# Two of the last products put behind the last projection, dummy activations that load function tables, and a last store in quarters

**Profiler page.** How to read it: one execution, slowest core, us unless ns; L and a number is a source line. 1 busy time by engine, 2 the same in 40 slices (tenths; PEclk the granted TensorE clock), 3 DMA queues, 4 the chain that set the end, 5 groups by cost and what they waited for, 6 DMA issues and landing times.

```text
span 1434.4 us, 20570 instructions; the slowest of 8 cores (1428.6 to 1434.4 us)
## 1 busy us (share of the span) xinstructions
PE 1371.7 (96%) x6930; PEld 638.1 (44%) x6930; DVE 712.1 (50%) x1230; ACT 447.1 (31%) x780; POOL 407.1 (28%) x254
## 2 busy tenths in 40 slices
PE   1899999999999999999999999999999999999996
PEld 1444444444444444444444444444444545444443
DVE  5566441562364266147336515623534665555554
ACT  3555523223232321323323232232222332323221
POOL 2006253635353444435353525345000000000000
PEclk9999999999999999999999999999999999999998
DMA  9922052535344444535352513231189134413102
GB/s 252 234 81 70 8 96 45 84 67 80 63 69 94 61 72 78 85 46 94 67 89 44 104 30 59 48 67 34 59 286 344 75 143 153 170 65 118 59 31 88
DMA packets 35189, 136.78 MB, mean 95 GB/s; under 512 B 4368, under 2 KB 12688, under 8 KB 28048
## 3 DMA queue, kind: packets, MB, share of 16 engines
q0 software_dynamic: 15264, 54.70, 24.2%
q1 hardware_dynamic: 19824, 80.77, 16.2%
HBM read 164.97 MB, written 37.75 MB: 141 GB/s over the span
## 4 chain that ended last, share of the span: by engine, by line
PE 87%; DVE 5%; issue 3%; ACT 2%; DMA 1%; POOL 0%; SPq 0%; DVEq 0%; ACTq 0%; POOLq 0%
PE ps L471 54%; PE ps L520 16%; PE ps L458 8%; PE ps L553 4%; PE ps L572 4%; DMA wat_s<-wat 1%; PE ps L533 1%; DVE mid L877 1%; DVE bst L744 1%; DVE tmp L865 1%; PE ps L441 1%; DVE mid L788 1%; PE ps L546 0%; DVE mid L781 0%; ACT xn L604 0%
## 5 line engine op out<-in xcount | busy, mean ns | idle before, releaser
L471 PE MATMUL ps<-xn,ring 128*128 128x512 bf16 x2240 | 506.3, 379 | 6.2 <-ACT tmp L660 5.5
L471 PE MATMUL ps<-tsum,ring 128*128 128x512 bf16 x1680 | 387.1, 380 | 2.9 <-POOL ring L387 2.5
L865 DVE TENSOR_TENSOR tmp<-tmp,ps 128x512 f32<-128x512 f32 x210 | 143.8, 685 | 436.8 <-PE ps L471 436.7
L471 PEld LDWEIGHTS ps<-xn,ring 128*128 128x128 bf16 x2240 | 218.0, 98 | 273.4 <-issue 12.5
L471 PEld LDWEIGHTS ps<-tsum,ring 128*128 128x128 bf16 x1680 | 164.6, 98 | 203.0 <-issue 7.3
L660 ACT ACTIVATE tmp<-ps 128x512 f32<-128x512 f32 x210 | 124.5, 596 | 371.0 <-PE ps L471 370.1
L379 POOL DMA_DIRECT2D ring<-wp x70 | 38.7, 555 | 476.7 <-PE ps L471 436.6
L458 PE MATMUL ps<-xn,ring 128*128 128x512 bf16 x640 | 142.4, 382 | 2.8 <-ACT xn L604 2.7
L877 DVE TENSOR_TENSOR mid<-mid,tmp 128x512 bf16<-128x512 bf16 x84 | 99.3, 1182 | 14.5 <-DVE tmp L865 14.5
L458 PEld LDWEIGHTS ps<-xn,ring 128*128 128x128 bf16 x640 | 62.3, 98 | 77.4 <-issue 6.7
L520 PE MATMUL ps<-xn 128*128 128x512 bf16 x384 | 86.5, 384 | 3.1 <-ACT ps L697 3.1
(11 more groups left out here) (104 smaller groups left out, 1009.4 us busy)
## 6 DMA issues: line engine op xcount, KB each, us to landing
ring<-wp POOLq DMA_DIRECT2D x80, 512.0 KB, 8.8
tsum<-x SPq DMA_DIRECT2D x16, 1024.0 KB, 12.2
ring<-x SPq DMA_DIRECT2D x10, 1024.0 KB, 5.2
out<-ring SPq DMA_DIRECT2D x10, 1024.0 KB, 3.9
gt<-mid SPq DMA_DIRECT2D x64, 128.0 KB, 2.8
wob<-wo POOLq DMA_DIRECT2D x16, 512.0 KB, 12.8
tmp<-x SPq DMA_DIRECT2D x6, 1024.0 KB, 14.9
xn<-wob SPq DMA_DIRECT2D x12, 512.0 KB, 15.1
```

The source lines that it names most:

```text
L471: mm = e.matmul(ps[bank][:, :], wpart(s, fixed[p])[:, k * 128:(k + 1) * 128], moving[p][h][:, k * 512:(k + 1) * 512], start=(first and k = ...
L865: e.tensor_tensor(dst, dst, ps[bank][:, :], ALU.add).then_inc(d_add, 1)
```

**Timings so far.**

| | before |
|---|---|
| time, median of 3 runs | 1435.12 us (1434.4 to 1436.21) |
| the profiled execution: time; span of the slowest core | 1436.0 us; 1434.4 us |
| TensorE (PE) busy | 1371.7 us, 96% |
| VectorE (DVE) busy | 712.1 us, 50% |
| ScalarE (ACT) busy | 447.1 us, 31% |
| GpSimd (POOL) busy | 407.1 us, 28% |
| granted TensorE clock, mean by core | 0.994 to 0.997 |

**Computes.**

```python
a = layernorm(x)                       # over the width
xn = a * rsqrt(mean(a*a) + eps) * rms_w
f = sigmoid(xn @ Wf.T + b_f)
z = (xn @ Wz.T) * sigmoid(xn @ Wzg.T)
h[t] = f[t] * h[t-1] + z[t]            # scan over the tokens
gated = silu(xn @ Wga.T) * (xn @ Wgb.T) * h
x = x + gated @ Wout.T + b_out + a     # layer 1
b = layernorm(x)
sc = b @ Wr.T                          # 32 scores, softmax, the top 2 kept
g = softmax(sc) * top2mask; g = g / (sum(g) + 1e-8)
out = x + (0.9 + 0.2 * (g @ sigmoid(attr @ Wa))) * sum_s g[s] * ((b @ U[s]) @ V[s])
```

**Change tried.** The steps N15, G14, V13, T15, H15, V14, G15 and V15 are taken out of the list and put behind the last W, in this order; before, V13 stood ahead of the last W, and G14 and V14 behind T15 and H15. The gated transposes get a second buffer. In the fast stage ScalarE applies a sigmoid or a silu to one column of ones ahead of the first copy of a block's first sigmoid or silu projection, and a logarithm ahead of the third stage. The store of chunk 15 becomes four, each behind its own V add.

```diff
--- before.py
+++ after.py
@@ -60,6 +60,9 @@
         last = at
         steps += [((at - 1, -1), ("N", c, 0)), ((at, 1), ("T", c, 0)), ((at + 1, 2), ("H", c, 0)),
                   ((at + 4, 3), ("G", c, 0)), ((at + 5, 4), ("V", c, 0))]
+    end = [("N", NC - 1), ("G", NC - 2), ("V", NC - 3), ("T", NC - 1), ("H", NC - 1), ("V", NC - 2), ("G", NC - 1), ("V", NC - 1)]
+    steps = [s for s in steps if s[1][:2] not in end]
+    steps += [((len(w) - 1, 1 + i), (kind, c, 0)) for i, (kind, c) in enumerate(end)]
     users = []
     for key, step in sorted(steps):
         if step[0] == "W":
@@ -130,6 +133,8 @@
     wab = sb("wab", [AD, 128], F32)
     awb = sb("awb", [128, NE], F32)
     h0 = sb("h0", [128, 1], BF16)
+    one = sb("one", [128, 1], F32)
+    table = sb("table", [128, 1], F32)
     bst = sb("bst", [128, 4 * 24], F32)
     mv = sb("mv", [128, NC * 2], F32)
     v2 = sb("v2", [128, NC * 2], F32)
@@ -196,7 +201,7 @@
     h2 = mid[:, 0:D]
     h2T = mid[:, D:2 * D]
     gu = [mid[:, 2 * D + i * ER:2 * D + (i + 1) * ER] for i in range(2)]
-    guT = mid[:, 2 * D + 2 * ER:2 * D + 3 * ER]
+    guT = [mid[:, 2 * D + (2 + i) * ER:2 * D + (3 + i) * ER] for i in range(2)]
     wbanks = (5, 1, 2, 0)
 
     l_id, l_wr = sem("l_id"), sem("l_wr")
@@ -245,6 +250,7 @@
             ring_users += [(kind, c, i) for i in range(ND)]
     ring_at = {u: i + 1 for i, u in enumerate(ring_users)}
     w_at = {u: i + 1 for i, u in enumerate(s for s in STEPS if s[0] == "W")}
+    v_at = {c: i for i, c in enumerate(c for kind, c, n in STEPS if kind == "V")}
     pre_at = {u[1:]: i + 1 for i, u in enumerate(s for s in STEPS if s[0] == "B")}
 
     def chain_at(c):
@@ -354,12 +360,18 @@
                     e.wait_ge(p_w, 32)
                     load_gt(3)
                 i = c % XSLOT
+                if c == NC - 1:
+                    for n in range(ND):
+                        w = slice(n * 512, (n + 1) * 512)
+                        e.wait_ge(d_ring, ring_at[("V", c, n)])
+                        e.dma_start(out=out_h[c * 128:(c + 1) * 128, w], in_=X[i][:, w]).then_inc(s_out[i], 16)
+                    break
                 e.wait_ge(d_ring, ring_at[("V", c, ND - 1)])
                 e.dma_start(out=out_h[c * 128:(c + 1) * 128, :], in_=X[i]).then_inc(s_out[i], 16)
                 if c + XSLOT < NC:
                     load_X(c + XSLOT)
             for i in range(XSLOT):
-                e.wait_ge(s_out[i], 16 * len(range(i, NC, XSLOT)))
+                e.wait_ge(s_out[i], 16 * (len(range(i, NC, XSLOT)) + (ND - 1 if i == (NC - 1) % XSLOT else 0)))
 
         @block.gpsimd
         def _(e):
@@ -569,7 +581,7 @@
                         bank = ps[wbanks[r % WB]]
                         e.wait_ge(d_ring, r - WB + 1)
                         for k in range(4):
-                            mm = e.matmul(bank[:, :], guT[:, k * 128:(k + 1) * 128],
+                            mm = e.matmul(bank[:, :], guT[c % 2][:, k * 128:(k + 1) * 128],
                                           v_sb[:, k * D + i * 512:k * D + (i + 1) * 512], start=(k == 0), stop=(k == 3))
                         mm.then_inc(p_v, 1)
                         r += 1
@@ -577,6 +589,14 @@
         @block.scalar
         def _(e):
             steps = 0
+
+            def load_table(function):
+
+                nonlocal steps
+                if steps:
+                    e.wait_ge(a_step, steps)
+                steps += 1
+                e.activation(table[:], one[:], function).then_inc(a_step, 1)
 
             def inverse_roots(c0, c1):
                 nonlocal steps
@@ -648,6 +668,7 @@
                 if more:
                     scaled_out(c + 3)
 
+            e.wait_ge(d_step, 1)
             for w, (M, pr, h) in enumerate(FAST):
                 bA = banks[w % 2][0]
                 s1, s5, s2 = part[w % 2]
@@ -669,6 +690,10 @@
                     gate(pr, m, t, src).then_inc(a_fn, 1)
 
                 last = pr in SCALAR_LAST
+                if pr == FF and h == 0:
+                    load_table(AF.Sigmoid)
+                elif pr == GA and h == 0:
+                    load_table(AF.Silu)
                 copy(0, 1, s1, 1)
                 if last:
                     finish(0, s1)
@@ -682,6 +707,7 @@
                     e.wait_ge(p_aw, 1)
                     e.activation(awb[:], ps[7][:, 0:NE], AF.Sigmoid).then_inc(a_aw, 1)
 
+            load_table(AF.Ln)
             for kind, c, n in STEPS:
                 if kind == "B":
                     r = ring_at[("W", c, n)] - 1
@@ -723,9 +749,9 @@
                     e.activation(pexp[:], sct[:], AF.Exp, bias=gv[:, 0:1], accum_out=gv[:, 1:2]).then_inc(a_exp, 1)
                 elif kind == "G":
                     e.wait_ge(p_g, c + 1)
-                    if c:
-                        e.wait_ge(p_v, 4 * c)
-                    e.activation(guT, psb[4][:, 0:ER], AF.Identity).then_inc(a_gt, 1)
+                    if c > 1:
+                        e.wait_ge(p_v, 4 * (v_at[c - 2] + 1))
+                    e.activation(guT[c % 2], psb[4][:, 0:ER], AF.Identity).then_inc(a_gt, 1)
 
         @block.vector
         def _(e):
@@ -799,6 +825,7 @@
                 else:
                     gated(m, t)
 
+            mark(e.memset(one[:], 1.0))
             mark(e.memset(wab[:], 1.0))
             mark(e.memset(h0[:], 0.0))
             mark(e.memset(top8[:], -1e30))
@@ -967,7 +994,7 @@
                 elif kind == "V":
                     for i in range(ND):
                         xs = x[:, i * 512:(i + 1) * 512]
-                        e.wait_ge(p_v, 4 * c + i + 1)
+                        e.wait_ge(p_v, 4 * v_at[c] + i + 1)
                         if i == 0:
                             e.wait_ge(a_h2, c + 1)
                         e.tensor_tensor(xs, xs, ps[wbanks[r % WB]][:, :], ALU.add).then_inc(d_ring, 1)
```

**Predicted.** TensorE, busy 96% of the span, sets the pace, so only its waits or lower-clock time can be won. 5.5 + 6.0 + 0.9 = 12.4 us gives 1422.7, put at 1423.6 us for small new waits, range 1419.5 to 1428.5.

**After the run.** Change in run time: -0.88%.

The kernel after takes 1423.01 us (median) against 1435.6 before; the ratio is 0.9912, 95% interval 0.9902 to 0.9923, a gain of 12.6 us. The forecast was 1423.6. One of the six runs of after, 1552.81 us, was in a slow state, with the four cores of one die at a granted clock of 0.91 to 0.92, and the ratio leaves it out.

What follows compares the result with a forecast made beforehand.

Steps and rivals of the forecast that it cites:

- the table loads: Fast products: two loads per block pair delay the second bank's copy; dummies remove all 5.5 us in 6 stalls.
- small new waits: No place named: allowance that puts the time at 1423.6 us instead of the 1422.7 of the sum.
- The end: After the last projection: V13 moved behind it, chunk 15's product with U ends near 1414.8 instead of 1420.8, 6.0 us.
- an earlier start of this projection: Last projection: starts near 1399.5 instead of 1402.98, so chunk 15's normalisation comes 3.5 us earlier while V13 runs.
- a clock that no longer falls: Chunk 15's product with U: back at 3.61 us, where it took 5.58 at a lower clock.
- chunk 15's product with U starts 4.0 us earlier: At the end: this product starts near 1411.2 instead of 1415.22.
- a wait for VectorE's copy behind V13's adds: At the end: V13's four adds (2.55 us) precede VectorE's copy of the transposes, put at 1410.6.
- The last store: End of the span: a quarter of the bytes lands about 0.9 us sooner, estimated from a whole store's 3.9 us.
- The forecast's danger: Dummies delay 14 blocks' first copies by 0.4 us or more, end stays at lower clock: 1440 us; slower 0.02, same 0.03.

**Why the prediction was right, and which of its terms were not.**

**The main cause is the table loads.** The forecast was 12.4 us less by the sum, and 1423.6 us as a time, with 0.9 kept back for small new waits; 1423.01 were measured, 12.6 less than before. The largest part is the dummy activations: with them alone on the kernel before, the fast stage lasted 851.1 us where it had lasted 859.0, and the kernel took 1428.2 us where it had taken 1435.4. ScalarE's load of 1.28 us had stood between VectorE's add and the copy that TensorE's fifth product waits for; ahead of the block's first copy ScalarE idles for 4.8 us even behind the dummy (2.2 in one of 14 places), and the load is free there. The Trainium skill, "ScalarE: Activation LUTs", section "What ACT_TABLE_LOAD costs", gives about 1283 ns for the load and a drain of about 1380 ns with it. The trace agrees with the load, 1.28 us; of a drain of that length it shows nothing, for in the kernel after a dummy starts 1.29 us after its load does (318.67 to 319.96), and this load 0.02 us behind the end of the copy ahead of it (318.65).

**That term was mis-sized: 5.5 us were put down, and the fast stage became 8.0 shorter.** The prediction took the sum of the waits on the copy, six stalls, from the chain of waits. The spacing of the matmuls tells more. At full speed one starts every 0.216 us; of the starts before, six ahead of the fifth product came late by 1.25 us (four) and 0.73 us (two), 6.5 us together, where the view of waits had 5.5. Seven more came late by 0.26 us, ahead of the silu projections, 1.8 us together, and that view has no row for them. 6.5 + 1.8 = 8.3, of which 0.3 is a wait elsewhere that grew. With dummies for the sigmoid alone the seven gaps stayed and the stage took 852.9 us, and with silu's too they are gone, so they are silu's loads. About 0.5 us of the 8.0 are lost again in the third stage, on every core and with the dummies alone too; why is not shown.

**The end was sized rightly where the clock stayed up.** The prediction put down 6.0 us for moving V13, chunk 13's product with V, behind the last projection, from an earlier start of this projection and from a clock that no longer falls. From chunk 14's product with U to the last add, the slowest core took 33.3 us before and 27.2 after, 6.1 less; the forecast that chunk 15's product with U starts 4.0 us earlier was met to 0.1 (19.2 us behind the start of chunk 14's before, 15.1 after). Both parts were shown: with V13 put back it is 34.1 us on one core, with V13 back and the idle time filled by matmuls without use 30.5, so there the clock is worth 3.6 and the earlier start 3.3. On the other cores the clock is worth 2.0 to 3.6, but for one that ran the product partly at the lower clock even so. In the time, V13's place is worth 1427.39 - 1423.01 = 4.4 us. The clock is the part that does not always come: on four of the eight cores after, the product with U still ran partly at the lower clock, 1.2 GHz, behind the 1.3 and 1.6 us of waits that are left (granted clock 0.68 over it on core 1), and their end is 1.3 to 1.7 us longer. The prediction named a wait for VectorE's copy behind V13's adds. It measured 1.57 us, but with V13 put back, and no such adds ahead of the copy, it is still 1.33: the adds cost 0.2.

**The last store was under-sized: 0.9 us were estimated, 1.5 measured.** The span ends 3.5 us after the last add begins on the slowest core, where it ended 5.0 us after it. A quarter lands 2.4 us after its issue, where a whole store took 3.9: the estimate was made from the 3.9 alone. The same shows in kernels that differ in much else: 5.0 us with the dummies alone, which store the chunk whole, and 3.6 with V13 put back, which stores it in quarters. The store in quarters was not tried by itself.

**The sum was hit partly because errors cancel.** Fast stage, end and store make 15.6 us between the slowest cores of the two traces, which are 13.3 apart. The other 2.3 lie in the third stage ahead of chunk 14's product with U, for which the prediction had only the 0.9 us that it kept back. Core 5 waited 3.28 us for the load of the gated tiles and then got the lower clock for most of 6.8 us (granted clock 0.58 on the mean). Core 3 of before had a wait of 2.7 us there and less of the lower clock behind it (0.75 over as long a stretch). That is 1.6 to 1.7 us; 0.5 is what the dummies lose again, and 0.1 a later start. The dummies do not bring the wait about: alone on the kernel before they had 2.3 us of it. So the store, the dummies and this stage were each missed by 0.6 to 2.5 us, and that the time came within 0.6 us of the forecast is in part luck.

The forecast's danger, that a dummy delays the first copy, did not come. Its price was not well summed either: 14 delays of 0.4 us in place of the stalls are 5.6 us against the 5.5 won, which alone gives the time of before and not 1440 us.

**What to carry to other kernels.**

A switch of ScalarE's table can be put where ScalarE waits anyway, by a dummy activation of the next function on one column; its price is read from the stream around it, that is from what the next engine waits for behind the load, and not from ScalarE's busy share, which was 31%. Where a stage is bound by one engine, sum what its instructions start late against their own spacing: short gaps that a table of waits leaves out came to 1.8 us here. When an engine waits at the end for a chain, move independent work of its own into the wait: it gains the time of that work and can keep the clock up (on four of the eight cores here), and the second part alone was worth as much as the first on the core where both were measured, 3.6 us and 3.3.

**What had not been expected.**

The wait ahead of the third stage's first projection falls mostly on one of two neighbouring cores. In the profiled execution after, cores 0, 2, 4 and 6 went on without a wait, and cores 1, 3, 5 and 7 waited 1.9 to 3.3 us; in other executions it is the other core of a pair, or both (1.7 us each on cores 0 and 1 with the dummies alone). The load that they wait for, 2 MB of gated tiles, took 7.7 us on core 4 and 10.2 on core 5, by the DMA view of the two cores (issue, KB each, us to landing):

```profile
xn<-gt SPq DMA_DIRECT2D x1, 2048.0 KB, 7.7
```

```profile
xn<-gt SPq DMA_DIRECT2D x1, 2048.0 KB, 10.2
```

The Trainium skill, "HBM Reference", section "Specifications (TRN2)", says that two cores share the bandwidth of one HBM domain. The pattern by pairs agrees with it, but no run here changed what the neighbour does, so the cause stays open. The metric is the slowest core, and in the profile of after this was a core that had waited here.
